# Row-split y products placed ahead of the output products in slots 2 to 7 of a group

## What was changed

In slots 2 to 7, in every group but g = 0 and g = 1, `y_products` is called right after the gate projection, with `y_waits` before that projection's last matmul; `out_products` comes after it. Slots 0 and 1, and the first two groups, keep their order.

```diff
-                    def gate_projection():
+                    def gate_projection(ahead=None):
...
-                        project(pG, wh[:, b0, HID:2 * HID], wl_[:, b0, HID:2 * HID], half).then_inc(g_proj, 1)
+                        project(pG, wh[:, b0, HID:2 * HID], wl_[:, b0, HID:2 * HID], half,
+                                ahead=ahead).then_inc(g_proj, 1)
...
                             x_projection()
                             turn_x()
-                            gate_projection()
+                            y_early = s > 1 and not first and not is_at(g, 1)
+                            gate_projection(ahead=y_waits if y_early else None)
+                            if y_early:
+                                y_products()
...
                         if lag2:
-                            out_products(ahead=y_waits if own else None)
+                            out_products(ahead=y_waits if own and not y_early else None)
                         elif own:
                             y_waits()
-                        if own:
+                        if own and not y_early:
                             y_products()
```

## The program it belongs to

```python
proj = input_states @ in_proj_w.T          # gate, x, B, C, dt
xBC = silu(conv4(xBC) + conv_b)            # causal, 4 taps per channel
scores = einsum('bcihn,bcjhn->bcijh', Cc, Bc) * Ldec * dtc
y = einsum('bcijh,bcjhp->bcihp', scores, xc) + D * x
g = y * silu(gate)                         # then a norm over each group's 1024 channels
g = (gg * rsqrt(mean(gg * gg) + EPS)) * norm_w
out = g @ out_w.T
```

## Where the time went without the edit

| | |
|---|---|
| time, median of 3 runs | 1785.16 us (1780.87 to 1787.03) |
| profiled execution | 1793.78 us |
| its span in the trace | 1792.0 us |
| TensorE busy | 1717.4 us (96%) |
| VectorE busy | 1419.1 us (79%) |
| ScalarE busy | 1095.7 us (61%) |
| GpSimd busy | 566.1 us (32%) |
| granted TensorE clock, mean | 0.983 |

### Profiler output for the unedited kernel

How to read it: one execution, slowest core, us unless ns; L and a number is a source line. 1 busy time by engine, 2 the same in 40 slices (tenths; PEclk the granted TensorE clock), 3 DMA queues, 4 the chain that set the end, 5 groups by cost and what they waited for, 6 DMA issues and landing times.

```text
span 1792.0 us, 35674 instructions
## 1 busy us (share of the span) xinstructions
PE 1717.4 (96%) x13120; PEld 1353.3 (76%) x13120; DVE 1419.1 (79%) x1884; ACT 1095.7 (61%) x1612; POOL 566.1 (32%) x420
## 2 busy tenths in 40 slices
PE   6898999999999999999999999999999999889998
PEld 3446777778787878777777777787878787668887
DVE  5997878878887888888888888888878888567764
ACT  6874566666766666667676666667666666431111
POOL 0001323343434343444344433434343434200000
PEclk9998999999999999999999999999999999899999
DMA  7321333333324243333344433323242433230000
GB/s 171 84 60 48 114 123 107 101 107 95 109 93 126 88 137 101 99 106 100 101 132 129 130 103 97 106 94 110 93 130 89 131 103 97 73 117 12 12 12 18
DMA packets 100255, 172.69 MB, mean 96 GB/s; under 512 B 15152, under 2 KB 48176, under 8 KB 99936
## 3 DMA queue, kind: packets, MB, share of 16 engines
q1 hardware_dynamic: 99616, 169.73, 30.6%
q0 software_dynamic: 576, 2.10, 0.4%
HBM read 152.37 MB, written 2.62 MB: 86 GB/s over the span
## 4 chain that ended last, share of the span: by engine, by line
PE 73%; DVE 16%; ACT 5%; issue 5%; DMA 1%; SPq 0%; POOL 0%; DVEq 0%; ACTq 0%; POOLq 0%
PE ps_O L518 7%; PE ps_O L522 7%; PE ps_O L519 7%; PE ps_X L518 7%; PE ps_X L522 6%; PE ps_X L519 6%; PE ps_G L522 5%; PE ps_G L518 5%; PE ps_G L519 5%; PE ps_T L644 3%; DVE xc L1308 3%; DVE fall L1377 2%; PE ps_T L621 2%; DVE acc L1355 2%; DVE gl L1141 2%
## 5 line engine op out<-in xcount | busy, mean ns | idle before, releaser
L470 POOL TENSOR_TENSOR wl_<-wraw,wh 128x512 fp32r<-128x512 f32 x256 | 354.8, 1407 | 386.5 <-ACT wh L867 386.5
L484 POOL TENSOR_TENSOR gacc<-gacc,gsq 128x512 f32<-128x512 f32 x112 | 167.4, 1495 | 519.5 <-ACT gsq L1048 519.5
L1308 DVE SCALAR_TENSOR_TENSOR xc<-ps_X,wo,xc 128x496 f32<-128x496 f32 (+2 forms) x384 | 273.6, 713 | 17.7 <-ACT xc L1005 4.9
L518 PE MATMUL ps_X<-xh,wh 128*128 128x512 f32 x512 | 216.2, 422 | 15.0 <-DVE xc L1308 15.0
L518 PE MATMUL ps_G<-xh,wh 128*128 128x512 f32 x512 | 210.2, 410 | 0.0
L518 PE MATMUL ps_O<-woh,gh 128*128 128x512 f32 x512 | 205.7, 402 | 0.8
L522 PE MATMUL ps_X<-xh,wl_ 128*128 128x512 f32 x512 | 204.6, 400 | 0.0
L522 PE MATMUL ps_O<-woh,gl 128*128 128x512 f32 x512 | 201.3, 393 | 2.7 <-DMA bd<-sco 1.8
L519 PE MATMUL ps_X<-xl,wh 128*128 128x512 f32 x512 | 203.7, 398 | 0.0
L519 PE MATMUL ps_O<-wol,gh 128*128 128x512 f32 x512 | 202.3, 395 | 0.0
L522 PE MATMUL ps_G<-xh,wl_ 128*128 128x512 f32 x512 | 202.0, 395 | 0.0
(11 more groups left out here) (307 smaller groups left out, 3824.8 us busy)
## 6 DMA issues: line engine op xcount, KB each, us to landing
wraw<-in_w_raw SPq DMA_DIRECT2D x130, 512.0 KB, 3.8
wo<-in_w_out SPq DMA_DIRECT2D x130, 259.5 KB, 3.9
da_rows<-row_store SPq DMA_DIRECT2D x256, 64.0 KB, 2.0
bd<-sco SPq DMA_DIRECT2D x256, 64.0 KB, 2.0
wbc<-in_w_bc SPq DMA_DIRECT2D x17, 517.0 KB, 6.2
xr<-in_x_cols SPq DMA_DIRECT2D x32, 256.0 KB, 6.8
stage<-in_w SPq DMA_DIRECT2D x4, 896.0 KB, 5.2
stage<-in_w2t SPq DMA_DIRECT2D x4, 896.0 KB, 4.6
```

What stands on the lines that cost most here:

```text
L470: nc.gpsimd.tensor_tensor(wl_[:, b1, cols], wraw[:, b1, cols], wh[:, b1, cols].bitcast(F32), ALU.subtract).then_inc(wl_done, 1)
L484: nc.gpsimd.tensor_tensor(gacc[:, :], gacc[:, :], src, ALU.add).then_inc(gacc_done, 1)
L518: pe.matmul(dst, sh, mh, start=(start and i == 0), stop=False)
L1308: ins = nc.vector.scalar_tensor_tensor(out=d[:, :, k:], in0=src[:, :, :L - k], scalar=w[:, CK - 1 - k:CK - k], in1=d[:, :, k:], op0=ALU.mu ...
```

## Timing with the edit

The edit cost 3.0% of the run time.

The changed kernel takes 1836.95 us (median of 4 runs, 1835.49 to 1840.23) beside 1783.47 us before: ratio 1.0296, 95% interval 1.0277 to 1.0315, so 53.5 us slower. The trace after spans 1833.7 us, with a mean granted TensorE clock of 0.980. The profiled execution before had a lower clock ahead of the changed groups (0.93 from 160 us to the start of g = 2 at 346.1 us; after, 0.97 to 337.6 us), so the two spans lie only 41.7 us apart and the mean clocks hardly differ.

A forecast was written before the change was run, and what follows sets the result against it. The prediction took TensorE's own pace to bound the kernel where the change acts. To 1785 us it added 34 us of slot 3 stalls, less about 2 us of small waits: 1817 us, range 1803 to 1826.

The forecast's parts named there:

- The side and the place: Whole kernel: slower by over 0.3%, chance 0.88; the loss was placed in slot 3 of the changed groups.
- The wait: Slot 3, last gate matmul: `bd` wanted at 981.17, whole near 983.7, a TensorE stall of about 2.4 us.
- Sum: 14 changed groups x 2.4 us = 34 us: Groups 2 to 15: slot 3 stalls cost 34 us, less about 2 us for small waits that go.
- Slots 5 and 7: VectorE gets y earlier, the scores move forward, and `bd` lands about 1 us before its need.
- The gain: TensorE's small waits: about 2 us go; taps come a little earlier, but hardly anything waited for them there.
- The way to the other side: `bd` of slot 3 also in time, most of 15.0 us on taps vanish: about 1774 us; faster by over 0.3%: 0.06.

## Looking back

### Why the prediction was wrong

The measured time, 1836.95 us, lies above the range of 1803 to 1826 us, whose centre was 1817. The side and the place were right; one term of the sum was missing.

- **Main cause of the outcome.** In slot 3 of each changed group the y products now wait for score blocks that haven't landed. With the new order in slot 3 alone the kernel took 1838.16 us; with that slot alone put back it took 1793.38 us, beside 1785.04 us without the change. The loss of 53.5 us has two parts: TensorE waits 36.4 us in 14 waits, and runs at half clock behind most of them, which costs some 20 us more.
- **The wait: right.** I had forecast that the chain of VectorE (last sums, scan, taps, scores) stays where it is, since it starts from the y products of slot 1, which don't move, and that `bd` is whole about 2.4 us after the last gate matmul wants it: 34 us in 14 groups. By the prediction's own lines it is 2.5 us (983.7 - 981.17). Measured: 36.4 us, 2.39 to 2.48 us in 12 groups, and 3.58 and 3.56 us in g = 8 and 9, where the four DMAs took 3.53 and 3.56 us to issue; 2.42 us is usual. The scores started 2.0 us before TensorE was ready for the last gate matmul, before (812.10 - 810.09 in g = 7) and after (820.68 - 818.67): the chain stayed where it was.
- **The step that failed: "Sum: 14 changed groups x 2.4 us = 34 us".** It took a stop of TensorE to cost its own length and nothing behind it. In 12 of 14 groups the y and output products of slot 3 then ran in part with the clock granted at half (matmuls 0.43 us apart in place of 0.23). Summed over the 14 groups these sections took 68.2 us, where the two groups at full clock give 3.46 us each, 48.4 us in all: 19.8 us lost. Before the change they took 51.2 us, as small gaps stood in them then (3.54 to 3.60 us a group, 4.53 in g = 2), so the sum from the traces is 36.4 + 68.2 - 51.2 = 53.4 us, beside the 53.5 us measured. That it is the clock was shown by keeping TensorE busy with useless matmuls in the wait: the wait stayed and the time fell by 21.6 us, to 1815.32 us, close to the 1817 us that I had forecast without that term.
- **Slots 5 and 7: right.** I had said that an earlier y moves the scores forward, so that `bd` lands about 1 us before its need. No wait shows there in the changed kernel. Where the last gate matmul waited, it started 3.88 us after the first `bd` issue (g = 7); by that, an estimate, `bd` was there 0.7 us before its need in slot 5 and 0.8 us in slot 7. With slot 3 put back, slot 5 waited 0.5 us in each group and the kernel stayed 8 us above the one before, since the scores of slot 4 then start from a y that had not moved; slot 7, whose y was early, had its 0.8 us all the same.
- **The gain: small, as forecast.** The waits for the taps went from 15.0 to 11.7 us. VectorE's idle time for y, which the change does cut (from 112.2 to 47.0 us), had hardly been what TensorE waited for.
- **The way to the other side** (`bd` of slot 3 in time after all, 1774 us) didn't come: the scores of slot 2 started at 817.94 after VectorE had waited 1.05 us for the decays of ScalarE, just as before, 1.05 us.

These lines, of g = 7 after, show the chain: VectorE is busy without a gap from the scan to the y of slot 2, so the y products of slot 2, though done earlier, are not read earlier.

```profile
810.48 2.13 DVE L1381 TENSOR_TENSOR_SCAN fall<-da_rows,after 128x512 f32<-128x512 f32 x1
812.53 2.19 DVE L1312 SCALAR_TENSOR_TENSOR xc<-ps_X,wo,xc 128x496 f32<-128x496 f32 x3
814.64 0.74 DVE L1341 SCALAR_TENSOR_TENSOR wol<-wo,woh 128x512 fp32r<-128x512 f32 x1
815.30 0.47 DVE L1329 SCALAR_TENSOR_TENSOR y<-xs,wo,ps_T 128x256 f32<-128x256 f32 x1
...
817.94 0.69 DVE L1389 TENSOR_TENSOR ddt<-dec,dtg 128x512 f32<-128x512 f32 x1 [1.05 <-ACT dec L1034]
```

The `bd` DMAs took a median of 2.0 us from issue to landing, before and after. The Trainium skill, "DMA: Bandwidth & Descriptors", section "Anatomy of one DMA", puts the fixed cost of a transfer (on GpSimd's path; these go by SyncE's) at about 2 us, most of it completion; the 2.0 us here are of that size, and no run here splits them.

### What to carry to other kernels

Before work is moved forward on the engine that bounds, take its newest input and ask where the chain that makes it starts: if that start doesn't move, the input doesn't either, however much idle time the engines between them show. Price a stop of TensorE twice, its length and the slow matmuls behind it; here 36 us of waits brought 20 us more. And a part of a change that is put back can take slack from the part that stays: with slot 3 in the old order, slot 5 was 0.5 us late.

### What the runs showed of the hardware

- A stop of TensorE of 2.4 to 2.5 us was enough to bring the clock from its level of 2.4 GHz to that of 1.2 GHz in 10 of 12 cases, and so were both stops of 3.6 us; in the other two, with a wait as long (2.46 us in g = 3, 2.45 us in g = 10), it stayed full. With the new order in slot 3 alone it was again two groups of 14 that kept the full clock, g = 4 and 10. What decides between them is open. Waits of 0.5 us (14 cases) and one of 1.11 us cost no clock. When the fall comes differs too. In g = 7 it came about a microsecond after work had gone on: the y products still ran at 1.00. In g = 4, behind 2.46 us, and in g = 9, behind 3.56 us, they ran at 0.50 already. The slow matmuls went on to about 561.7 in g = 4, 3.7 us from the end of the wait, and to about 1008.6 in g = 9, 6.2 us from it:

```profile
558.50:559.50 1.00, 1.00 (x33) 0.93 (x32) 0.43 (x1) 0.69 (x2) 0.00 (x0) 0.50 0.45 131
1003.10:1004.10 1.00, 1.00 (x33) 0.94 (x32) 0.00 (x0) 0.60 (x1) 0.00 (x0) 0.50 0.52 152
```

Here are the wait and the output products of slot 3 in g = 10, at full clock:

```profile
1092.21 0.50 PE L522 MATMUL ps_G<-xh,wl_ 128*128 128x512 f32 x1 [2.45 <-DMA bd<-sco]
```

```profile
1093.30:1095.90 2.60, 2.60 (x16) 2.17 (x13) 1.76 (x4) 0.92 (x3) 0.00 (x0) 1.00 0.71 235
```

- The matmuls of 512 columns start 0.43 us apart at the low level. The Trainium skill, "TensorE: Matmul & The Clock Gate", section "Wait — 56ns, not 53.3ns?", gives 426.7 ns start to start for 512 columns with a cold array; the trace agrees. At the high level it gives 215.7 ns, and this kernel's matmuls, each with its own weight load, start 0.23 us apart.
- Four `bd` DMAs in a row usually take 2.42 us to issue; now and then 3.4 to 3.6 us, in the kernel before too. Before, nobody waited for it; after, in g = 8 and 9 the wait was more than 1 us longer. With the new order in slot 3 alone the wait of g = 9 was as long though its issues took 2.43 us, so the issue is not all of it. Why it happens was not tried.
